# Graph attention: odd sums ahead of the next queries, a rearranged front, segment marks and node loads, and later word of landed gathers

## What was changed

In the edge phase TensorE adds up the odd sums ahead of the next pair's even queries. Node lists are loaded one pair ahead into six buffers instead of four. GpSimd tells of a group's landing two groups on, ahead of that group's second gather, instead of one group on, ahead of its fourth. In the front, three of the five blocks of x, its tail and the edge lists are loaded through GpSimd, and the clearing of q is cut in six and awaited piece by piece. In the merge, the marks of segments are made on 8 partitions before they are spread, not on 4 after. The node phase's weights, first tiles, lists and setup are loaded and computed in the merge phase, at the far end of SBUF (`lay_out_late`).

```diff
@@ front_phase
+    OWN = 2
+    SHARES = 6
+    SHARE = -(-NT // SHARES)
+        def clear_q(pool, k):
+            if k == 0:
+                pool.wait_ge(iotas, 3)
+            else:
+                pool.wait_ge(q_clear, k)
+            nc.gpsimd.memset(c.q[96:P, k * SHARE:min((k + 1) * SHARE, NT), :], 0.0).then_inc(q_clear, 1)
+        def load_x(eng, k):
+            rows = T.x[k * PER * R:(k + 1) * PER * R, :].rearrange("(t p) f -> p t f", p=R)
+            for share in (slice(0, EVEN), slice(EVEN, R)):
+                eng.dma_start(X[share, k * PER:(k + 1) * PER, :], rows[share]).then_inc(c.x_in[k], 16)
         @block.sync
-            for k in range(LOADS):
...
+            for k in range(OWN):
+                load_x(sp, k)
         @block.gpsimd
-            nc.gpsimd.memset(c.q[96:P, 0:NT, :], 0.0).then_inc(q_clear, 1)
...
+            clear_q(pool, 0)
+            for k in range(OWN, LOADS):
+                load_x(pool, k)
+                clear_q(pool, k - OWN + 1)
+            pool.wait_ge(tail_set, 1)
+            pool.dma_start(X[0:TAIL, NT - 1, :], T.x[(NT - 1) * R:N, :]).then_inc(c.x_in[LOADS], 16)
             pool.wait_ge(pads_set, 3)
+            for lst, tile in ((T.dst, dst_i), (T.src, src_i)):
...
+            for k in range(LOADS - OWN + 1, SHARES):
+                clear_q(pool, k)
         @block.scalar
-            act.wait_ge(q_clear, 1)
...
+                if t % SHARE == 0:
+                    act.wait_ge(q_clear, t // SHARE + 1)
@@ edge_phase
-    NN, NE3, NPV, NF = 4, 3, 2, 3
+    NN, NE3, NPV, NF = 6, 3, 2, 3
         @block.sync
-                    s, u = 2 * i + h, 2 * m + h
+                    s, u = 2 * i + 2 + h, 2 * m + 2 + h
                     wait(sp, hot_w_ready, s - NN + 1)
-                    sp.dma_start(nodes[:, u % NN, :], T.dst_pad[bass.ds(ea[h] * EG, EG)].partition_broadcast(P)).then_inc(nodes_in[u % NN], 16)
+                    sp.sem_inc(load_begins, 1)
+                    sp.dma_start(nodes[:, u % NN, :], T.dst_pad[bass.ds(ea_next[h] * EG, EG)].partition_broadcast(P)).then_inc(nodes_in[u % NN], 16)
         @block.gpsimd
-                    if g == G - 1 and e >= 1:
-                        landed((u - 1) % U, k if u else k - 1)
+                    if g == 1 and e >= 2:
+                        landed((u - 2) % U, k if u >= 2 else k - 1)
         @block.tensor
+                if old:
+                    sum_up(2 * i - 3, 2 * m - 3, 2 * (m % 2) + 1, 1)
                 if within(i, 0, NP - 1):
                     queries(2 * i + 2, 0, even)
-                if old:
-                    sum_up(2 * i - 3, 2 * m - 3, 2 * (m % 2) + 1, 1)
                 if fresh:
                     sum_up(2 * i - 2, 2 * m - 2, 2 * b1, 0)
@@ merge_phase
         @block.sync
+            sp.wait_ge(pads_set, 1)
+            sp.dma_start(parts[:, 0:ET - 1, :], T.part_tab[0:(ET - 1) * P, :].rearrange("(t p) f -> p t f", p=P)).then_inc(parts_in, 16)
...
             sp.dma_start(T.xt_tab.rearrange("r f -> (r f)").rearrange("(p t f) -> p t f", p=16, f=ZERO_RUN),
                          bcast(blank[:, :].unsqueeze(1), 1, NT * R * (F + H) // (16 * ZERO_RUN))).then_inc(xt_zero, 16)
...
         @block.vector
+            link(nc.vector.tensor_scalar(far, first_code, float(R), P - 1.0, ALU.max, ALU.min))
+            link(nc.vector.tensor_tensor(far, far, first_code, ALU.not_equal))
+            link(nc.vector.tensor_scalar(fines[:, :, 0], far, -BIG, None, ALU.mult))
...
+            v.wait_ge(fines_summed, 1)
+            nc.vector.tensor_tensor(c.peaks.rearrange("p a e -> p (a e)"), c.peaks.rearrange("p a e -> p (a e)"), fines_ps, ALU.add).then_inc(peaks_set, 1)
...
-            link(nc.vector.tensor_tensor(far, far, first_code, ALU.not_equal))
-            link(nc.vector.scalar_tensor_tensor(first, far, -BIG, first, ALU.mult, ALU.add))
...
+            v.wait_ge(w_in, 16 * 10)
+            nc.vector.memset(c.eps, EPS)
...
         @block.tensor
+            pe.wait_ge(fines_set, 1)
+            nc.tensor.matmul(fines_ps, pick.rearrange("p q h -> p (q h)"), fines.rearrange("p a e -> p (a e)"),
+                             start=True, stop=True).then_inc(fines_summed, 1)
+            pe.wait_ge(peaks_set, 1)
@@ node_phase
         @block.vector
-            v.wait_ge(w_in, 16 * 10)
-            link(nc.vector.memset(eps, EPS))
...
-            nc.vector.tensor_copy(need, last_f).then_inc(need_ready, 1)
```

More of the change, by code:

```diff
@@ L553, in edge_phase @@
         kv_landed = sem("kv_landed")
+        flags_in = [sem(f"flags_in{u}") for u in range(NF)]
+        hot_w_ready, hot_e_ready, prod_ready, score_ready = sem("hot_w_ready"), sem("hot_e_ready"), sem("prod_ready"), sem("score_ready")
+        kv_in = [sem(f"kv_in{u}") for u in range(U)]
         nodes_in = [sem(f"nodes_in{u}") for u in range(NN)]
-        flags_in = [sem(f"flags_in{u}") for u in range(NF)]
-        kv_in = [sem(f"kv_in{u}") for u in range(U)]
         part_out = [sem("part_out0"), sem("part_out1")]
-        hot_w_ready, hot_e_ready, prod_ready, score_ready = sem("hot_w_ready"), sem("hot_e_ready"), sem("prod_ready"), sem("score_ready")
         ahead_ready, peak_ready, shift_ready, acc_ready = sem("ahead_ready"), sem("peak_ready"), sem("shift_ready"), sem("acc_ready")
@@ L605, in body @@
                 new, old = within(i, 0, NP), within(i, 4, NP + 4)
+                ahead_of = within(i, 0, NP - 1)
                 def store(h):
@@ L635, in body @@
                     load_code(1)
+                if ahead_of:
+                    ea_next = groups(sp, load(sp, i + 1))
                     load_nodes(0)
@@ L641, in body @@
                     load_flags(1)
+                if ahead_of:
                     load_nodes(1)
+            first = groups(sp, load(sp, 0))
+            for h in range(2):
+                sp.dma_start(nodes[:, h, :], T.dst_pad[bass.ds(first[h] * EG, EG)].partition_broadcast(P)).then_inc(nodes_in[h], 16)
             loop(sp, NP + 4, body)
@@ L671, in _, with build_hot_w @@
         def _(v):
[L672 to L674 removed]
+            def build_hot_w(s, u, turn, h):
+                v.wait_ge(nodes_in[u % NN], 16 * (turn + 1))
                 wait(v, qe_ready, s - 1)
@@ L844, in _, with lay_out_late, keep @@
             loop(pe, LAST, body)
+def lay_out_late(T):
+    c = T.c
+    at = TOP
+    def keep(shape, dt=fp32):
+        nonlocal at
+        size = 1
+        for n in shape[1:]:
+            size *= n
+        at -= size
+        return carve(T.arena, at, shape, dt)
+    KF, KH = F // P, HID // P
+    c.w1, c.w2, c.wx = keep([P, KF, HID]), keep([P, KH, F]), keep([P, KF, F + 2 * H])
+    c.att, c.attw = keep([P, 2, F]), keep([P, F])
+    c.gain, c.shift, c.b2 = keep([R, F]), keep([R, F]), keep([R, F])
+    c.b1, c.slope, c.b1n = keep([P, KH]), keep([P, KH]), keep([P, KH])
+    c.edge_src, c.edge_dst = keep([P, NT], i32), keep([P, NT], i32)
+    c.last_dst, c.need, c.last_f = keep([1, NT], i32), keep([1, NT], i32), keep([1, NT])
+    c.hin, c.xin = keep([R, 2, F]), keep([R, 2, F])
+    c.eps = keep([R, 1])
+    c.late = at
+    assert at >= TOP - NT * F, at
 def merge_phase(nc, T):
@@ L853, in merge_phase @@
     at = c.base
+    lay_out_late(T)
     def take(shape, dt=fp32):
@@ L867, in merge_phase @@
     most = take([H, 2 * NE])
-    far, none, node = take([H, NE]), take([H, NE]), take([H, NE])
+    none, node = take([H, NE]), take([H, NE])
     begun = take([H, NE + 1])
     pick = take([Q, Q, H])
-    strip = take([Q, NP, 2])
+    strip, fines, marks = take([Q, NP, 2]), take([Q, NP, 2]), take([Q, NP, 2])
+    far = take([Q, NP])
     entry = take([P, ET, 4 * H])
@@ L881, in merge_phase @@
     path_row = take([1, CS], i32)
-    assert at <= TOP, at
+    assert at <= c.late, at
     flat = top.rearrange("p a q e -> p (a q e)")
     first, last = (top.rearrange("p a q e -> p (a q) e")[:, :, e] for e in range(2))
-    first_code, last_code = (code.rearrange("p a q e -> p (a q) e")[:, :, e] for e in range(2))
+    fresh_of = fresh[:, 0:2 * NE].rearrange("p (a q e) -> p a q e", q=Q, e=2)
+    node_of = node.rearrange("p (a q) -> p a q", q=Q)
+    fines_ps = T.psum[0:Q * H, 6, 0:2 * NP]
     ps = T.psum
@@ L902, in merge_phase @@
         sums_ready, scaled, merged, rows_ready = sem("sums_ready"), sem("scaled"), sem("merged"), sem("rows_ready")
+        fines_set, fines_summed, peaks_set, x_clear = sem("fines_set"), sem("fines_summed"), sem("peaks_set"), sem("x_clear")
+        w_in, last_in = sem("w_in"), sem("last_in")
+        c.idx_in, c.h_in = T.outer.enter_context(nc.semaphore("idx_in")), [T.outer.enter_context(nc.semaphore(f"h_in{b}")) for b in range(2)]
         block = ctx.enter_context(nc.Block())
@@ L911, in _ @@
         def _(sp):
+            sp.wait_ge(pads_set, 1)
+            sp.dma_start(parts[:, 0:ET - 1, :], T.part_tab[0:(ET - 1) * P, :].rearrange("(t p) f -> p t f", p=P)).then_inc(parts_in, 16)
```

(104 more changed lines are left out.)

57 lines of the change are left out of this document (18 added, 39 removed).

## The computation

```python
h = relu(layernorm(x))                       # x: 6250 x 256, float32
q, k, v = ((h @ W).reshape(N, 4, 64) for W in (Wq, Wk, Wv))
e = einsum('ehd,ehd->eh', k[src], q[dst]) / 16     # 200000 edges, sorted by dst
ex = exp(e - segment_max(e, dst)[dst])
a = ex / segment_sum(ex, dst)[dst]
rst = layernorm(segment_sum(v[src] * a[..., None], dst).reshape(N, F) + h) * g + b
hid = rst @ W1 + b1
x = x + layernorm(rst + where(hid > 0, hid, alpha * hid) @ W2 + b2) * g + b
h = relu(layernorm(x)); xt = (h @ weight).reshape(N, 4, 64)
al = leaky_relu(dot(xt, attn_l)[src[:N]] + dot(xt, attn_r)[dst[:N]], 0.01)
x = x + repeat(einsum('nh,nhd->nd', softmax(al), xt[dst[:N]]), 4)
```

## The kernel as it stood

| what | us |
|---|---|
| median of three runs | 3332.52 (3322.58 to 3337.17) |
| profiled execution, its own time | 3311.16 |
| span of its trace | 3309.4 |
| TensorE matmul busy | 2534.2 (77%) |
| VectorE busy | 2626.4 (79%) |
| ScalarE busy | 2299.1 (69%) |
| GpSimd busy | 1683.8 (51%) |

### One profiled run, no edit

One profiled execution on the slowest core, in us unless ns is written; L12 is line 12 of the kernel. 1 busy time (PEld: TensorE's weight loads), 2 busy tenths in 40 slices (PEclk: granted clock), 3 DMA queues, 4 the chain that ended last, 5 costly groups with the idle time before them and its releaser, 6 DMA issues. The chain is left out here.

```text
span 3309.4 us, 80093 instructions
## 1 busy us (share of the span) xinstructions
PE 2534.2 (77%) x11256; PEld 1925.2 (58%) x11257; DVE 2626.4 (79%) x4907; ACT 2299.1 (69%) x9425; POOL 1683.8 (51%) x1699
## 2 busy tenths in 40 slices
PE   5977777777787778788778877878873856899960
PEld 3545555555565555556556655656651646788850
DVE  5657788888888888888888888888876855788956
ACT  1238788888888888888888888888881024577740
POOL 2147777777776666666666666666630005000016
PEclk8999999999999999999999999999995568899985
DMA  7457777777777777777777676676647027111112
GB/s 166 144 172 225 223 225 233 226 227 216 222 221 219 218 211 212 206 212 211 209 203 210 200 208 199 191 202 199 196 123 102 1 50 92 55 44 45 44 29 79
DMA packets 356334, 551.94 MB, mean 167 GB/s; under 512 B 128096, under 2 KB 247262, under 8 KB 356037
## 3 DMA queue, kind: packets, MB, share of 16 engines
q0 software_dynamic: 130224, 419.32, 43.1%
q1 hardware_dynamic: 224997, 129.25, 16.1%
q10 hardware_dynamic: 816, 0.79, 0.1%
HBM read 506.24 MB, written 42.92 MB: 166 GB/s over the span
## 5 line engine op out<-in xcount | busy, mean ns | idle before, releaser
L662 POOL DMA_INDIRECT arena<-kv_tab,arena x1564 | 1534.7, 981 | 719.9 <-issue 466.0
L762 ACT ACTIVATE arena<-arena 128x64 f32 x7072 | 1740.0, 334 | 96.3 <-ACT arena L782 59.0
L802 PE MATMUL psum<-arena 128*128 (+1 forms) x3536 | 881.6, 392 | 265.2 <-DVE arena L689 218.0
L810 PE MATMUL psum<-arena 128*128 128x260 f32 x3536 | 862.3, 390 | 46.2 <-ACT arena L762 33.5
L802 PEld LDWEIGHTS psum<-arena 128*128 128x128 f32 x3536 | 638.3, 190 | 402.5 <-issue 319.4
L810 PEld LDWEIGHTS psum<-arena 128*128 128x128 f32 x3536 | 657.2, 191 | 212.9 <-issue 73.3
L689 DVE TENSOR_TENSOR arena<-arena,psum 128x1024 f32<-128x1024 f32 x442 | 539.7, 1221 | 66.0 <-POOLq L652 52.2
L693 DVE TENSOR_REDUCE arena<-arena 128x16 f32<-128x1024 f32 x442 | 536.8, 1215 | 7.6
L682 DVE TENSOR_TENSOR arena<-arena 128x512 f32<-128x512 f32 x442 | 302.1, 683 | 0.0
L749 DVE SCALAR_TENSOR_TENSOR arena<-arena,psum 128x260 f32 (+1 forms) x221 | 106.9, 484 | 244.8 <-PE psum L810 244.6
L1427 POOL DMA_INDIRECT arena<-al_tab,arena x51 | 64.4, 1262 | 414.6 <-PEq L1417 399.4
(11 more groups left out here) (221 smaller groups left out, 2159.9 us busy)
## 6 DMA issues: line engine op xcount, KB each, us to landing
arena<-dst_pad SPq DMA_DIRECT2D x442, 128.0 KB
arena<-kv_tab,arena POOLq DMA_INDIRECT x1564
kv_tab<-arena SPq DMA_DIRECT2D x51, 224.0 KB
arena<-code_tab SPq DMA_DIRECT2D x442, 2.0 KB
arena<-flag_tab SPq DMA_DIRECT2D x442, 8.0 KB
part_tab<-arena SPq DMA_DIRECT2D x442, 4.1 KB
xt_tab<-arena SPq DMA_DIRECT2D x1, 6422.8 KB, 72.3
xt_tab<-arena SPq DMA_DIRECT2D x51, 125.9 KB
```

Of the source, the lines that this page charges most:

```text
L662: pool.indirect_dma_start(out=kv[:, u, g, :], out_offset=None, in_=T.kv_tab[:, :], in_offset=bass.IndirectOffsetOnAxis(ap=c.source[:, e, g ...
L762: o = nc.scalar.activation(pv[:, b, g, h, 0:D], kv[:, bass.ds(buffer, 1), g, F + h * D:F + (h + 1) * D].rearrange("p a d -> p (a d)"), ACT ...
L802: o = nc.tensor.matmul(qe[h][:, g, :], hot_w[:, h, g * P:(g + 1) * P], qw, start=True, stop=True)
L810: o = nc.tensor.matmul(sums[h], hot_e[:, u % NE3, g, :], pv[:, b, g, :, :].rearrange("p h w -> p (h w)"), start=(g == 0), stop=(g == G - 1))
```

## A guess before measuring

Edge phase bounded by ScalarE's busy time and the even sums, early on by GpSimd's gathers; 145 us there, front 15, merge 10, node phase 20: 190 off 3332.5, forecast 3145 us, range 3095 to 3225.

## Measured

Slower: a run takes 2.2% more time than it did.

The changed kernel is slower: 3402.74 us (median of four runs, 3396.47 to 3409.89) against 3329.95 us of the kernel before in the same comparison, a ratio of 1.0219 with a 95% interval of 1.0185 to 1.0254. The profiled execution has a span of 3406.1 us, 96.7 us more than before.

A forecast was written before the change was run, and what follows sets the result against it.

The forecast's parts named there:

- The node lists loaded a pair ahead: Edge phase, SyncE's loads of node lists: the prediction named no gain or cost for them.
- the sum: Gains added up: edge phase 25 + 3 x 40 = 145 us, front 15, merge 10, node phase 20; together 190 us.
- With the sums ahead of the queries, VectorE's wait for the odd sums goes: Edge phase: odd sums should end before VectorE gets there, removing its wait of 60.8 us in 500.
- ScalarE's work and the even sums then bound the pair, 40 of 500 us are gained: Edge phase: ScalarE, busy 429.66 of 500 us, allows at most 48 gained; with the even sums, 40 taken.
- Nothing is gained before 600 us, since GpSimd issues a gather each 1.27 us: Early edge phase: gather issue allows no gain before 600 us, at most 27 us from 600 to 1000.
- The front gives 15 us, since a store of h stands behind SyncE's loads: Front: ScalarE waits 20.8 us for that store; loads partly moved to GpSimd should gain 15 us.
- The merge gives 10 us, the node phase 20: Shorter list operations minus new links: 10 us; the 13.2 us weights wait and setup go under the merge: 20 us.
- The strongest way to the other side: Edge phase: landings told 2.5 us later make six buffers the pace, costing 160 us, about 3450 us; slower overall 0.05.

## Afterwards

### Why the prediction was wrong

The forecast was 3145 us, faster with a chance of 0.92; measured were 3402.7 us. The main cause of the slowdown is the jump back of SyncE's edge loop. Each engine's loop is written for six step pairs, one turn, and then jumps back. Loading the node lists a pair ahead made SyncE's loop 285 instructions long where it had 236, and once in each turn SyncE then issued a store of partial sums 4.2 to 7.4 us late (32 times in 32 turns; before never over 1.4 us). With that loop alone written out, so that it never jumps, the changed kernel took 3224.6 us, 178 us less; with the node lists alone put back it took 3241.2 us; and when 48 idle signals were put into that short loop, with the loads untouched, it took 3376.6 us. The chain is in the trace: the store goes late, VectorE waits up to 5.5 us for it ahead of its add of the odd sums, TensorE idles and comes back at a granted clock of 0.54, and the pair takes 13 to 14 us in place of 9.4.

The steps, one by one:

- *The node lists loaded a pair ahead have no term in the sum.* This step failed first: they were put at nothing, without a reason. Through the longer loop they cost 162 us (3402.7 against 3241.2 us with the node lists put back), which turned a gain into a loss.
- *With the sums ahead of the queries, VectorE's wait for the odd sums goes.* Right: 60.8 us in 500 became 3.6.
- *ScalarE's work and the even sums then bound the pair, 40 of 500 us are gained.* This step failed too. It counted durations and dependences, and took each engine to be ready with its next instruction. The kernel had slack between the engines, and two pauses for code fell into it: one that the change made (SyncE) and one that was there before (ScalarE, about 1 us once a turn). With the wait on the odd sums gone, a stop of 1.7 us on ScalarE held TensorE 3.1 us, let its clock fall and cost the pair 3 to 4 us. That the old order absorbs the stops shows with the node lists put back: 12 of 202 pairs took over 12 us with the sums behind the queries, 28 of 208 with the sums ahead. So the order of the sums was worth 67 us there (3308.2 against 3241.2 us), not 145. With ScalarE's loop written out as well, the kernel with the node lists put back took 3143.1 us, with a mean of 9.56 us a pair for 10.21. By the traces that is 32 of 500 us, where 40 were taken, and 136 us in the edge phase, where the sum had 145; both may be low, since the profiled execution of the kernel before was some 20 us quicker than its others. That the time lies so near the forecast is in part luck, since the bounds held only for a kernel without pauses that the sum did not know of.
- *Nothing is gained before 600 us, since GpSimd issues a gather each 1.27 us.* The limit was as read: from 500 to 600 us the kernel with ScalarE's loop written out issued 76 gathers, not more than the 79 of the kernel before. It did not decide the outcome.
- *The front gives 15 us, since a store of h stands behind SyncE's loads.* Wrong in its reason: 3.7 us came. SyncE issued that store at 17.5 us in place of 38.5, and ScalarE waited 20.80 us for it, as before (20.82). From 20 to 40 us the DMA engines' busy share was 1.06 and 1.00: they were full with the blocks of x and the edge lists, whoever had issued these, and the store landed only when this was over. The 3.7 us came ahead of that wait: h was begun at 16.86 us in place of 20.57.
- *The merge gives 10 us, the node phase 20.* Together 28.6 us against 30, but by luck in part. Two terms came about as forecast: the lists took 8.6 us less from the last add to the first long scan (43.8 to 35.2 us; ten operations, not eleven, became short ones, over 221 elements in 8 partitions), and the setup and the wait for weights between the phases fell from 20.4 to 1.8 us. Two that were not in the sum cancelled: the later steps of the merge ran 114.2 us in place of 102.6, the first of them with pauses of about 2 us each on VectorE while the DMA engines were still 0.89 busy clearing a table, and 11.2 us were gained from the node phase's first tile on (its fourth tile began 18.6 us after the first, before 27.4). The setup, 5 us, now stands where VectorE had waited 6.3 us for TensorE.
- *The strongest way to the other side: word of landings 2.5 us late makes the ring of six buffers the pace.* It fell: with the word put back beside the node lists the kernel took 3239.1 us, against 3241.2 us with the node lists alone put back. The kernel did end on that side, but by another way, one that the forecast did not have.

The pauses are loads of code by what the runs show together. The instruction queue moved 278 packets before, 449 after and 449 with the padding alone. Packets of code were moved in all 32 of SyncE's gaps after and in all 33 with the padding, and at that place hardly ever in the kernels with the short loop (once in 34 turns before). Without the jump the pauses went on both engines. The Trainium skill, page "Runtime: NRT & Kernel Launch", section "Instruction fetch mechanics", says that a sequencer fetches its code in blocks of 256 instructions over a DMA queue of its own, and that a taken branch to a place outside the two blocks at hand stalls for a fetch. The traces agree with the stall and with the queue. They do not give its threshold: SyncE paused at 284 and 285 instructions and not at 236, but VectorE's loop of 326 has only some 0.2 us of idle time without a shown cause in a turn (1.4 us in eight places at its multiply, 1500 to 2000 us). Where the loop lies against the blocks may decide; that was not tried.

### What to carry to other kernels

Instructions that only issue or count are not free in a loop: ask how long each engine's loop becomes, and look in the trace for gaps that come once a turn on an engine that waits for nothing. Before a wait is taken out, look for the small pauses that it hides, since they can cost more than their length once the engines follow each other closely (here 1.7 us on one engine cost a pair 3 to 4 us). And moving an issue to another engine did not help here, because the issue was not what was late: look first at how busy the DMA engines are at that time.

### What the runs showed of the hardware

- A jump back held SyncE's next store up 4.2 to 7.4 us at 285 instructions, 3.0 to 5.4 us at 284, and at most 1.4 us at 236; ScalarE's loop of 519 stopped among its products for up to 1.9 us before and up to 2.8 us with the change or parts of it, about once a turn.
- Each of the late stores at 284 and 285 instructions had at least one packet of 8 KB of the instruction queue moved in the gap ahead of it.
- Straight code of some 17,000 instructions on ScalarE ran without a pause over 0.7 us from 300 to 2400 us that the profile does not explain, and loaded less code in sum (199 packets of the instruction queue against 278 with the loop).
- After idle times of 3.14 and 4.89 us on TensorE, eight passes took 2.77 and 3.83 us in place of 2.02, at a granted clock of 0.89 and 0.54 in the ten microseconds around: a pause elsewhere was paid twice, once as idle time and once as slower passes.
